# VectorE reads message tiles 2 and 3 between the sums of the second evaluation and its cast

## The chip, the cores and the metric

The program runs on one core of one Trainium2 chip. The core has five engines that run side by side and meet at semaphores: TensorE (PE, matmuls; its weight loads are listed apart as PEld), VectorE (DVE), ScalarE (ACT), GpSimd (POOL) and SyncE (SP), which only issues transfers here. The metric is the device time of one execution in microseconds, lower is better; for the kernel before it is the median of three runs.

## The reference

The input `x` is (16, 1024, 256), 16 independent graphs ("batches" below) of 1024 nodes. Two layers are computed. Layer 0 changes only the first 25 nodes of each graph and is done once, ahead of everything. Layer 1, which takes nearly all of the time, is for each batch:

```
h      = max(layernorm(x), 0)
c      = relu(bn1(conv1d(h, 1 tap)));  xc = relu(bn2(conv1d(c, 17 taps)) + h)
s      = h @ w_se.T + b_se             # 3 columns
A      = exp(-|s_i - s_j|^2) * adj
msg    = relu(h @ w_msg.T + b_msg)
xn     = A @ msg
gi, gh = [xc, xn] @ w_ih.T + b_ih,  h @ w_hh.T + b_hh
r, z   = sigmoid(gi_r + gh_r), sigmoid(gi_z + gh_z)
out    = x + (1 - z) * tanh(gi_n + r * gh_n) + z * h
```

## The kernel before

Channels (256) lie as two chunks of 128 partitions; nodes lie along the free dimension, as two halves of 512 or as eight message tiles of 128. Every factor of a product is split into a high and a low f16 part (`h_hi`, `h_lo` and so on), and each product is three f16 matmuls: high by high, high by low, low by high. ScalarE usually makes the high part, and VectorE or GpSimd the low one, by subtraction.

The 17-tap convolution ("conv2") is done by evaluation at points: VectorE takes the output of the first convolution (`evac`) for one chunk and forms eight weighted sums of its phases in `mix` (15 instructions, all from the helper `combine`, line 1118). That is an *evaluation*; there is one for each of the two chunks. It ends with a cast of the eight rows to f16 (`seq_hi`, line 1159) and a subtraction for the rest (`seq_lo`, line 1161). Both read 2056 elements a partition. TensorE's conv2 of the batch reads them (line 1553) and waits for them by `sum_done`.

The *message* for tile t is a TensorE product of 6 matmuls (line 1458) into one of two PSUM banks, in turn (`bank_msg`). VectorE then reads the bank by two instructions: three columns go to `emb` (line 1171), and 256 to `mf[t % 4]` (line 1174), which increments `msg_f`. ScalarE applies relu to `mf` (line 926), and makes `m_hi` from it (line 929); GpSimd subtracts to get `m_lo` (line 871). Since the banks alternate, TensorE may write tile t only when tile t - 2 has been read: `pe.wait_ge(msg_f, T * b + t - 1)`. `embed` makes from `emb` the two stacks `RS`, `LS` (lines 1202, 1203), which TensorE transposes some steps into conv2 (line 1470).

No scheduler orders the work: each engine runs its own list of instructions, in the order of the Python code. While TensorE computes the gates of batch b (line 1401), the other engines already prepare batch b + 1. At that passage from one batch to the next TensorE's list is: gates HN0, R0, first convolution 0, IN0, first convolution 1, Z0, message tiles 0 and 1, HN1, tiles 2 and 3, R1, tiles 4 and 5, IN1, tiles 6 and 7, Z1; then conv2 of b + 1. VectorE's list there: reset 0, evaluation 0, candidate 0, the first part of evaluation 1 (two sums), message tiles 0 and 1, the rest of evaluation 1 with cast and subtraction, message tiles 2 and 3, difference 0 (line 1340, two instructions), result 0 (lines 1348 and 1350, two each), message tiles 4 and 5, reset 1, candidate 1, tiles 6 and 7, embed, difference 1, result 1. There are 16 batches and 15 passages. Ahead of the first batch, the two evaluations are done one after the other, and all eight message tiles behind them.

Of the kernel before, what the change touches and what calls it, by code (L numbers as in the profile page):

```python
# [22 lines left out]
ALU = mybir.AluOpType  # L23
# [23 lines left out]
def wait(engine, sem, value):  # L47

    if isinstance(value, int) and value <= 0:
        return  # L50
    engine.wait_ge(sem, value)


def build(nc, x, adj_t, adj_head, l0_w1, l0_w2, l0_b1, l0_b2, fusion_w, masks, ones_row, eye_d, weights, cols_d, row_d, out):
    B, N, D = x.shape
    HID = l0_w1.shape[-1]
    C = D // P
# [6 lines left out]
    V = N // FOUR  # L64
# [33 lines left out]
    with ExitStack() as ctx:  # L98
        def sem(name):
            return ctx.enter_context(nc.semaphore(name))  # L100
# [76 lines left out]
        with ExitStack() as l0:  # L177
            def sb(name, shape, dt=F32):
                return l0.enter_context(nc.sbuf_tensor(name, shape, dt))
# [28 lines left out]
            mv0 = sb("mv0", [P, Q, 2])  # L208
            rs0 = sb("rs0", [P, Q])
            at = [C * B * sum(n for _, n in RUN[:g]) for g in range(NG + 1)]  # L210
            aggregated = sb("aggregated", [P, max(at[NG], 2 * Q * D)])
            gT = [aggregated[:, at[g]:at[g + 1]].rearrange("p (c n) -> p c n", c=C) for g in range(NG)]
# [421 lines left out]
        mix = sb("mix", [P, 9, V + 2])  # L634
# [3 lines left out]
        seq_hi = sb("seq_hi", [P, C, len(POINTS), V + 2 * PAD], F16)  # L638
        seq_lo = sb("seq_lo", [P, C, len(POINTS), V + 2 * PAD], F16)
# [53 lines left out]
        pe_c2 = sem("pe_conv2_products")  # L693
# [29 lines left out]
        t_step = sem("t_step")  # L723
        sum_done = sem("sum_done")
# [25 lines left out]
        def bank_msg(b, t):  # L750

            return (4, 5)[t % 2] if b == 0 else (0, 1)[t % 2]
# [19 lines left out]
        PLUS, MINUS, HALVES, ENDS = range(len(GROUPED))  # L772
# [9 lines left out]
        def finished(b, m, group):  # L782

            return len(GROUPED) * (C * b + m) + group + 1

        def summed(b, m, n):

            return STEPS * (C * b + m) + n
# [269 lines left out]
        def _(dve):  # L1058
# [44 lines left out]
            def rows_at(first, apart):  # L1103
                return mix[:, first:first + apart + 1:apart, 0:V + 1]

            def row(n):
                return mix[:, n, 0:V + 1]

            TRANSFORMS = 16

            def evaluate(b, c, part):

                i = C * b + c
                x = evac[:, c]
                now, later = slice(0, V + 1), slice(1, V + 2)

                def combine(dst, one, by, other, op):
                    nc.vector.scalar_tensor_tensor(dst, one, by, other, ALU.mult, op).then_inc(t_step, 1)  # L1118

                def after(n):  # L1120
                    dve.wait_ge(t_step, TRANSFORMS * i + n)

                low, mid, high = x[:, 1:3, now], x[:, 3:5, now], x[:, 1:3, later]
                if part == 0:
                    if c == 0:
                        wait(dve, c2_step, summed(b, 0, 0))
                    else:
                        dve.wait_ge(sum_done, i)
                    dve.wait_ge(act_h1, 6 * b + 3 * c + 3)
                    combine(rows_at(4, 1), x[:, 2:4, later], 1.0, x[:, 0:2, now], ALU.subtract)  # L1130
                    combine(rows_at(6, 1), x[:, 2:4, now], 1.0, x[:, 0:2, later], ALU.subtract)
                    return
                combine(rows_at(0, 1), mid, -4.25, high, ALU.add)
                combine(rows_at(2, 1), mid, -1.25, high, ALU.add)
                after(2)
                combine(rows_at(6, 1), rows_at(6, 1), 5.25, rows_at(4, 1), ALU.add)
                after(3)
                combine(rows_at(0, 1), low, 1.0, rows_at(0, 1), ALU.add)
                after(4)
                combine(rows_at(2, 1), low, 0.25, rows_at(2, 1), ALU.add)  # L1140
                after(5)
                combine(rows_at(5, 3), mid, -5.0, high, ALU.add)
                after(6)
                combine(row(4), row(1), 1.0, row(0), ALU.subtract)
                after(8)
                combine(rows_at(5, 3), low, 4.0, rows_at(5, 3), ALU.add)
                after(9)
                combine(row(1), row(1), 1.0, row(0), ALU.add)
                after(11)
                combine(row(0), row(2), -2.0, row(3), ALU.add)  # L1150
                after(12)
                combine(row(3), row(2), 2.0, row(3), ALU.add)
                after(13)
                combine(row(2), row(5), -0.5, row(8), ALU.add)
                after(14)
                combine(row(5), row(5), 0.5, row(8), ALU.add)
                wait(dve, pe_c2, finished(b - 1, C - 1, ENDS))
                after(15)
                nc.vector.tensor_copy(seq_hi[:, c, :, 1:V + 2], mix[:, 0:8, 0:V + 1]).then_inc(t_step, 1)  # L1159
                after(16)  # L1160
                nc.vector.tensor_tensor(seq_lo[:, c, :, 1:V + 2], mix[:, 0:8, 0:V + 1],  # L1161
                                        seq_hi[:, c, :, 1:V + 2], ALU.subtract).then_inc(sum_done, 1)

            def message(b, ts):
                for t in ts:
                    bank = bank_msg(b, t)
                    if t == 0:
                        wait(dve, act_exp, PIECES * b)
                        wait(dve, stack_done, b)
                    dve.wait_ge(pe_msg, T * b + t + 1)  # L1170
                    nc.vector.scalar_tensor_tensor(emb[:, t, 0:3], ps[:, bank, D:MW], 1.0 / WSCALE, row_b[:, D:MW],
                                                   ALU.mult, ALU.add)
                    wait(dve, pool_mlo, T * b + t - 3)
                    nc.vector.scalar_tensor_tensor(mf[:, t % 4], ps[:, bank, 0:D], 1.0 / WSCALE, row_b[:, 0:D],  # L1174
                                                   ALU.mult, ALU.add).then_inc(msg_f, 1)
# [30 lines left out]
            def body(b, p, q, last):  # L1206
# [121 lines left out]
                def candidate(m):  # L1328
                    for h in range(H):
                        i = 4 * b + 2 * m + h  # L1330
                        dve.wait_ge(pe_in, i + 1)
                        dve.wait_ge(g_rh, i + 1)
                        nc.vector.scalar_tensor_tensor(cand[m][:, h], ps[:, BANK_IN[m][h], :], 1.0 / WSCALE, cand[m][:, h],  # L1333
                                                       ALU.mult, ALU.add).then_inc(g_cand, 1)

                def difference(m):
                    for h in range(H):
                        cut = slice(h * HALF, (h + 1) * HALF)
                        dve.wait_ge(pool_d, 4 * b + 2 * m + h + 1)
                        nc.vector.tensor_tensor(res[:, m, cut], res[:, m, cut], h_lo[:, p, m, cut], ALU.add).then_inc(g_dlo, 1)  # L1340

                def result(m):
                    for h in range(H):
                        i = 4 * b + 2 * m + h
                        cut = slice(h * HALF, (h + 1) * HALF)
                        dve.wait_ge(g_dlo, i + 1)
                        dve.wait_ge(act_z, i + 1)
                        nc.vector.scalar_tensor_tensor(res[:, m, cut], tz[:, h], 1.0, res[:, m, cut], ALU.add, ALU.mult).then_inc(g_mix, 1)
                        dve.wait_ge(g_mix, i + 1)
                        nc.vector.scalar_tensor_tensor(res[:, m, cut], res[:, m, cut], 0.5, cand[m][:, h],  # L1350
                                                       ALU.mult, ALU.add).then_inc(g_res, 1)

                reset(0)
                if not last:
                    evaluate(b + 1, 0, 0)
                    evaluate(b + 1, 0, 1)
                candidate(0)
                if not last:
                    evaluate(b + 1, 1, 0)
                    message(b + 1, (0, 1))  # L1360
                    evaluate(b + 1, 1, 1)
                    message(b + 1, (2, 3))
                difference(0)
                result(0)
                if not last:
# [14 lines left out]
            for c in range(C):  # L1380
                evaluate(0, c, 0)
                evaluate(0, c, 1)
            message(0, range(T))
            embed(0, True)
            batches(dve, body)
            add_rows(B - 1, range(4))

# [307 lines left out]
```

## Time and profile before

| | us |
|---|---|
| median of the runs | 2179.68 |
| lowest and highest | 2178.79, 2181.41 |
| profiled execution, its own time | 2177.79 |
| span of its profile | 2176.0 |
| TensorE busy | 2062.0 (95%) |
| VectorE busy | 1591.1 (73%) |
| ScalarE busy | 867.1 (40%) |
| GpSimd busy | 603.5 (28%) |

The profile is that of one execution. The times in its views count from the first instruction. An engine's instruction is named by the line of the kernel that issued it, its output and its inputs. Instructions on one engine can overlap by some hundredths of a microsecond, since the next one begins while the last one drains; so starts, not ends, tell how far apart they are. A duration includes what an instruction waits for after it has started.

### The profile page before, as it was taken

The page shows a single profiled execution, that of the slowest core. Times are in us where ns is not written, and L with a number is a line of the kernel's source. Part 1 is how long each engine was busy: PE and PEld are TensorE (multiplying, and loading weights), DVE is VectorE, ACT ScalarE, POOL GpSimd, SP SyncE. Part 2 cuts the span into 40 slices and gives each one's busy share as a digit, 9 for nine tenths or more (in the row PEclk, how much of TensorE's full clock was granted, in tenths as well). Part 3 has the DMA queues.
Part 4 walks back from the last instruction along what each step waited for, and adds up shares of the span by engine and source line. Part 5 has one row for each costly group of instructions (what it writes and reads, how often), then busy time and mean ns, then how long its engine had stood idle before and what let it go on. Part 6 is the DMA issues. An engine that isn't in the chain of part 4 may idle for free.

```text
span 2176.0 us, 33725 instructions
## 1 busy us (share of the span) xinstructions
PE 2062.0 (95%) x13076; PEld 1296.8 (60%) x13076; DVE 1591.1 (73%) x3021; ACT 867.1 (40%) x1534; POOL 603.5 (28%) x494
## 2 busy tenths in 40 slices
PE   6529999999999999999999999999999999999998
PEld 5416565564756566474756657475665747565564
DVE  5976776877777687867768687776868777676863
ACT  3315344343434434343434434343343434334341
POOL 3304132242313223231413324131332414132230
PEclk9769999999999999999999999999999999999999
DMA  6111021120202122020312212031211203021020
GB/s 217 58 48 59 30 85 52 49 88 22 95 21 93 44 64 73 30 93 15 96 41 69 69 30 97 11 100 37 73 64 30 98 11 108 29 83 54 26 72 31
DMA packets 68902, 134.00 MB, mean 62 GB/s; under 512 B 8453, under 2 KB 12165, under 8 KB 68741
## 3 DMA queue, kind: packets, MB, share of 16 engines
q1 hardware_dynamic: 66102, 129.22, 18.2%
q10 hardware_dynamic: 2640, 2.62, 0.4%
q8 instruction: 103, 1.69, 0.3%
q14 instruction: 57, 0.47, 0.1%
HBM read 114.58 MB, written 17.24 MB: 61 GB/s over the span
## 4 chain that ended last, share of the span: by engine, by line
PE 70%; DVE 18%; issue 5%; ACT 2%; POOL 0%; DVEq 0%; ACTq 0%
PE ps L1553 27%; PE ps L1401 20%; PE ps L1501 15%; DVE mix L1118 13%; PE ps L1486 3%; PE ps L1458 2%; DVE seq_hi L1159 2%; PE ps L1414 1%; PE ps L1427 1%; DVE a_lo L1333 1%; DVE mf L1174 1%; PE ps L1470 1%; ACT E L942 1%; ACT evac L917 1%; DVE c2f L1100 1%
## 5 line engine op out<-in xcount | busy, mean ns | idle before, releaser
L1553 PE MATMUL ps<-seq_hi,w_hi 128*128 128x256 f16 x1856 | 507.7, 274 | 17.9 <-DVE seq_lo L1161 17.9
L1553 PE MATMUL ps<-seq_lo,w_hi 128*128 128x256 f16 x1856 | 507.2, 273 | 0.0
L1553 PE MATMUL ps<-seq_hi,w_lo 128*128 128x256 f16 x1856 | 506.7, 273 | 0.0
L877 POOL TENSOR_TENSOR a_lo<-E,a_hi 128x512 f16<-128x512 f32 x256 | 338.0, 1323 | 579.5 <-ACT a_hi L951 579.5
L1212 DVE SCALAR_TENSOR_TENSOR E<-E,adj 128x512 f32<-128x512 f32 x256 | 219.8, 864 | 259.8 <-ACT E L942 259.8
L942 ACT ACTIVATE E<-ps,nsq 128x512 f32<-128x512 f32 x256 | 175.9, 687 | 403.2 <-POOL a_lo L877 257.7
L1553 PEld LDWEIGHTS ps<-seq_lo,w_hi 128*128 128x128 f16 x1856 | 181.6, 98 | 65.2 <-issue 0.3
L1553 PEld LDWEIGHTS ps<-seq_hi,w_hi 128*128 128x128 f16 x1856 | 181.0, 98 | 56.7 <-issue 9.5
L884 POOL TENSOR_TENSOR a_hi<-h_hi,a_lo 128x512 f32<-128x512 f16 x32 | 46.8, 1482 | 592.6 <-ACT a_lo L1031 592.6
L1553 PEld LDWEIGHTS ps<-seq_hi,w_lo 128*128 128x128 f16 x1856 | 181.2, 98 | 23.5
L1501 PE MATMUL ps<-a_lo,m_hi 128*128 128x512 f16 x512 | 194.0, 379 | 0.0
L1501 PE MATMUL ps<-a_hi,m_lo 128*128 128x512 f16 x512 | 194.0, 379 | 0.0
L1501 PE MATMUL ps<-a_hi,m_hi 128*128 128x512 f16 x512 | 194.0, 379 | 0.0
L871 POOL TENSOR_TENSOR m_lo<-mf,m_hi 128x256 f16<-128x256 f32 x128 | 113.1, 892 | 281.1 <-ACT m_hi L929 279.5
L951 ACT ACTIVATE a_hi<-E 128x512 f16<-128x512 f32 x256 | 159.4, 623 | 30.0 <-DVE E L1212 22.1
L1118 DVE SCALAR_TENSOR_TENSOR mix<-evac 128x514 f32<-128x514 f32 x160 | 127.5, 838 | 43.9 <-ACT evac L917 43.8
L1401 PE MATMUL ps<-h_hi,w_hi 128*128 128x512 f16 x512 | 152.3, 379 | 3.3 <-ACT evac L917 1.8
L1401 PE MATMUL ps<-h_lo,w_hi 128*128 128x512 f16 x512 | 152.3, 379 | 0.0
L1401 PE MATMUL ps<-h_hi,w_lo 128*128 128x512 f16 x512 | 152.3, 379 | 0.0
L926 ACT ACTIVATE mf<-mf 128x256 f32<-128x256 f32 x128 | 52.4, 409 | 245.3 <-DVE mf L1174 245.3
L1401 PE MATMUL ps<-E,w_hi 128*128 128x512 f16 x384 | 145.5, 379 | 0.0
L1326 DVE SCALAR_TENSOR_TENSOR a_lo<-tr,a_lo 128x512 f32<-128x512 f32 x32 | 20.7, 687 | 138.3 <-ACT tr L1017 138.3
(197 smaller groups left out, 3844.4 us busy)
## 6 DMA issues: line engine op xcount, KB each, us to landing
adj<-in_adj_t SPq DMA_DIRECT2D x256, 256.0 KB, 2.8
xrow<-in_x SPq DMA_DIRECT2D x16, 512.0 KB
tr<-in_x SPq DMA_DIRECT2D x32, 256.0 KB, 3.1
out<-c2f SPq DMA_DIRECT2D x32, 256.0 KB, 2.3
out<-tr SPq DMA_DIRECT2D x32, 256.0 KB, 2.2
xrow<-in_x SPq DMA_DIRECT2D x16, 484.0 KB
c2f<-in_x SPq DMA_DIRECT2D x32, 242.0 KB
w_raw<-in_weights SPq DMA_DIRECT2D x8, 512.0 KB, 4.5
```

What stands on the lines that cost most here:

```text
L871: nc.gpsimd.tensor_tensor(m_lo[:, t], mf[:, t % 4], m_hi[:, t], ALU.subtract).then_inc(pool_mlo, 1)
L877: nc.gpsimd.tensor_tensor(a_lo[:, j % T], E[:, j % 2], a_hi[:, j % T], ALU.subtract).then_inc(pool_alo, 1)
L884: nc.gpsimd.tensor_tensor(res[:, m, h * HALF:(h + 1) * HALF], h_hi[:, p, m, h * HALF:(h + 1) * HALF], cand[m][:, h], ALU.subtract).then_in ...
L926: nc.scalar.activation(mf[:, t % 4], mf[:, t % 4], ACT.Relu).then_inc(act_relu_m, 1)
L942: nc.scalar.activation(E[:, j % 2], ps[:, BANK_DIST[j % 2], :], ACT.Exp, bias=nsq[:, j % T:j % T + 1]).then_inc(act_exp, 1)
L951: nc.scalar.activation(a_hi[:, j % T], E[:, j % 2], ACT.Copy).then_inc(act_ahi, 1)
L1118: nc.vector.scalar_tensor_tensor(dst, one, by, other, ALU.mult, op).then_inc(t_step, 1)
L1212: nc.vector.scalar_tensor_tensor(E[:, j % 2], E[:, j % 2], ASCALE, adj[:, j % ADJ_RING], ALU.mult, ALU.mult).then_inc(a_done, 1)
L1401: out_ins[h] = nc.tensor.matmul(ps[:, bank, :], wt, v(h), start=(start and n == 0), stop=(stop and n == 2))
L1486: nc.tensor.matmul(ps[:, BANK_DIST[j % 2], :], LT[:, t * P:(t + 1) * P], RT[:, h * HALF:(h + 1) * HALF], start=True, stop=True).then_inc(p ...
L1501: ins = nc.tensor.matmul(ps[:, BANK_NMP[h][d], :], w[:, t, cut], v[:, t], start=(t == 0 and n == 0), stop=(t == T - 1 and n == 2))
L1553: ins = nc.tensor.matmul(ps[:, group, at:at + V], w[:, col:col + P], v[:, k, row, shift:shift + V], start=(first_one and i == 0), stop=(la ...
```

## The change

The cast and the subtraction that end an evaluation are moved out of its second part into a third one, a function of its own, `split_evaluated`. Ahead of the first batch and for evaluation 0 the third part is called right behind the second. For evaluation 1 in the passages the call stands behind `message(b + 1, (2, 3))`. All waits are those of before.

```diff
+            def split_evaluated(i, b, c):
+
+                wait(dve, pe_c2, finished(b - 1, C - 1, ENDS))
+                dve.wait_ge(t_step, TRANSFORMS * i + 15)
+                nc.vector.tensor_copy(seq_hi[:, c, :, 1:V + 2], mix[:, 0:8, 0:V + 1]).then_inc(t_step, 1)
+                dve.wait_ge(t_step, TRANSFORMS * i + 16)
+                nc.vector.tensor_tensor(seq_lo[:, c, :, 1:V + 2], mix[:, 0:8, 0:V + 1],
+                                        seq_hi[:, c, :, 1:V + 2], ALU.subtract).then_inc(sum_done, 1)
...
+                if part == 2:
+                    split_evaluated(i, b, c)
                     return
...
                 combine(row(5), row(5), 0.5, row(8), ALU.add)
-                wait(dve, pe_c2, finished(b - 1, C - 1, ENDS))
-                after(15)
-                nc.vector.tensor_copy(seq_hi[:, c, :, 1:V + 2], mix[:, 0:8, 0:V + 1]).then_inc(t_step, 1)
-                after(16)
-                nc.vector.tensor_tensor(seq_lo[:, c, :, 1:V + 2], mix[:, 0:8, 0:V + 1],
-                                        seq_hi[:, c, :, 1:V + 2], ALU.subtract).then_inc(sum_done, 1)
...
                     evaluate(b + 1, 0, 0)
                     evaluate(b + 1, 0, 1)
+                    evaluate(b + 1, 0, 2)
                 candidate(0)
                 if not last:
                     evaluate(b + 1, 1, 0)
                     message(b + 1, (0, 1))
                     evaluate(b + 1, 1, 1)
                     message(b + 1, (2, 3))
+                    evaluate(b + 1, 1, 2)
                 difference(0)
                 result(0)
...
             for c in range(C):
                 evaluate(0, c, 0)
                 evaluate(0, c, 1)
+                evaluate(0, c, 2)
```

VectorE's list in the first passage, before, from the last five sums of evaluation 1 to result 0. Line 1118 is a sum, 1159 the cast, 1161 the subtraction, 1171 and 1174 read a message tile (2, then 3), 1340 is difference 0, 1348 and 1350 are result 0:

```order
L1118 SCALAR_TENSOR_TENSOR mix<-mix 128x257 [waits t_step] x5
L1159 CAST seq_hi<-mix 128x8x257 [waits t_step,pe_conv2_products]
L1161 TENSOR_TENSOR seq_lo<-mix,seq_hi 128x8x257 [waits t_step]
L1171 SCALAR_TENSOR_TENSOR emb<-ps,row_b 128x3 [waits pe_msg]
L1174 SCALAR_TENSOR_TENSOR mf<-ps,row_b 128x256 [waits pool_mlo]
L1171 SCALAR_TENSOR_TENSOR emb<-ps,row_b 128x3 [waits pe_msg]
L1174 SCALAR_TENSOR_TENSOR mf<-ps,row_b 128x256 [waits pool_mlo]
L1340 TENSOR_TENSOR a_hi<-a_hi,h_lo 128x512 [waits pool_d] x2
L1348 SCALAR_TENSOR_TENSOR a_hi<-a_lo,a_hi 128x512 [waits act_z,g_dlo]
L1350 SCALAR_TENSOR_TENSOR a_hi<-a_hi,a_lo 128x512 [waits g_mix]
```

The same place of VectorE's list now. The lines are those of the changed file: 1127 for 1118, 1177 and 1180 for 1171 and 1174, 1115 and 1117 for 1159 and 1161, 1346, 1354 and 1356 for 1340, 1348 and 1350:

```order
L1127 SCALAR_TENSOR_TENSOR mix<-mix 128x257 [waits t_step] x5
L1177 SCALAR_TENSOR_TENSOR emb<-ps,row_b 128x3 [waits pe_msg]
L1180 SCALAR_TENSOR_TENSOR mf<-ps,row_b 128x256 [waits pool_mlo]
L1177 SCALAR_TENSOR_TENSOR emb<-ps,row_b 128x3 [waits pe_msg]
L1180 SCALAR_TENSOR_TENSOR mf<-ps,row_b 128x256 [waits pool_mlo]
L1115 CAST seq_hi<-mix 128x8x257 [waits t_step,pe_conv2_products]
L1117 TENSOR_TENSOR seq_lo<-mix,seq_hi 128x8x257 [waits t_step]
L1346 TENSOR_TENSOR a_hi<-a_hi,h_lo 128x512 [waits pool_d] x2
L1354 SCALAR_TENSOR_TENSOR a_hi<-a_lo,a_hi 128x512 [waits act_z,g_dlo]
L1356 SCALAR_TENSOR_TENSOR a_hi<-a_hi,a_lo 128x512 [waits g_mix]
```

The four instructions on tiles 2 and 3 have moved in front of the cast and the subtraction; nothing else in the row has moved, and no wait is new.

TensorE's list, before, at the end of gate R1 (line 1401) and at message tile 4 (line 1458), whose first matmul waits until tile 2 has been read:

```order
L1401 MATMUL ps<-RT,w_lo 128x512
L1401 MATMUL ps<-E,w_lo 128x512
L1458 MATMUL ps<-w_hi,h_hi 128x259 [waits msg_f]
L1458 MATMUL ps<-w_lo,h_hi 128x259
L1458 MATMUL ps<-w_hi,h_lo 128x259
```

The same place now, with the changed file's lines 1410 and 1467:

```order
L1410 MATMUL ps<-RT,w_lo 128x512
L1410 MATMUL ps<-E,w_lo 128x512
L1467 MATMUL ps<-w_hi,h_hi 128x259 [waits msg_f]
L1467 MATMUL ps<-w_lo,h_hi 128x259
L1467 MATMUL ps<-w_hi,h_lo 128x259
```

TensorE's list is as it was, but for the line numbers. The same holds for the other engines.

## Rows read from the trace of the kernel before

**Rows 1.** The page's head: span, then busy time and share by engine.

```profile
span 2176.0 us, 33725 instructions
...
PE 2062.0 (95%) x13076; PEld 1296.8 (60%) x13076; DVE 1591.1 (73%) x3021; ACT 867.1 (40%) x1534; POOL 603.5 (28%) x494
```

**Rows 2.** The page's chain that ended last, shares by engine.

```profile
PE 70%; DVE 18%; issue 5%; ACT 2%; POOL 0%; DVEq 0%; ACTq 0%
```

**Rows 3.** TensorE's waits: line, releaser, us in total, times, longest.

```profile
PE ps L1458 <- DVE mf L1174: 17.4, 15, 1.5
...
PE ps L1427 <- DVE c2f L1100: 3.2, 16, 0.4
```

**Rows 4.** TensorE's timeline, message tile 4 of three passages: start, duration, idle before.

```profile
279.98 0.28 PE L1458 MATMUL ps<-w_hi,h_hi 128*128 128x259 f16 x1 [1.15 <-DVE mf L1174]
...
1284.74 0.28 PE L1458 MATMUL ps<-w_hi,h_hi 128*128 128x259 f16 x1 [1.15 <-DVE mf L1174]
...
2038.04 0.28 PE L1458 MATMUL ps<-w_hi,h_hi 128*128 128x259 f16 x1 [1.14 <-DVE mf L1174]
```

**Rows 5.** One batch: length, busy PE, PEld, DVE, ACT, POOL; granted clock, DMA.

```profile
1112.00:1238.00 126.00, 124.67 (x801) 77.70 (x800) 94.52 (x182) 52.13 (x94) 35.59 (x29) 1.00 0.18 59
```

**Rows 6.** TensorE's timeline in the passage at 1159 us.

```profile
1149.99 0.28 PE L1458 MATMUL ps<-w_hi,h_lo 128*128 128x259 f16 x1
...
1157.66 0.38 PE L1401 MATMUL ps<-E,w_lo 128*128 128x512 f16 x1
1159.19 0.28 PE L1458 MATMUL ps<-w_hi,h_hi 128*128 128x259 f16 x1 [1.15 <-DVE mf L1174]
...
1165.71 0.27 PE L1458 MATMUL ps<-w_hi,h_hi 128*128 128x259 f16 x1
```

**Rows 7.** VectorE's timeline in the same passage.

```profile
1152.80 2.26 DVE L1118 SCALAR_TENSOR_TENSOR mix<-mix 128x257 f32<-128x257 f32 x5
1155.16 1.23 DVE L1159 CAST seq_hi<-mix 128x2056 f16<-128x2056 f32 x1
1156.43 2.30 DVE L1161 TENSOR_TENSOR seq_lo<-mix,seq_hi 128x2056 f16<-128x2056 f32 x1
1158.65 0.15 DVE L1171 SCALAR_TENSOR_TENSOR emb<-ps,row_b 128x3 f32<-128x3 f32 x1
1158.72 0.41 DVE L1174 SCALAR_TENSOR_TENSOR mf<-ps,row_b 128x256 f32<-128x256 f32 x1
...
1159.44 1.28 DVE L1340 TENSOR_TENSOR a_hi<-a_hi,h_lo 128x512 f32<-128x512 f32 x2
1160.65 1.16 DVE L1348 SCALAR_TENSOR_TENSOR a_hi<-a_lo,a_hi 128x512 f32<-128x512 f32 x1
1161.84 1.04 DVE L1350 SCALAR_TENSOR_TENSOR a_hi<-a_hi,a_lo 128x512 f32<-128x512 f32 x1
1162.81 0.68 DVE L1348 SCALAR_TENSOR_TENSOR a_hi<-a_lo,a_hi 128x512 f32<-128x512 f32 x1
1163.52 0.69 DVE L1350 SCALAR_TENSOR_TENSOR a_hi<-a_hi,a_lo 128x512 f32<-128x512 f32 x1
...
1164.20 0.41 DVE L1174 SCALAR_TENSOR_TENSOR mf<-ps,row_b 128x256 f32<-128x256 f32 x1
...
1173.41 0.18 DVE L1203 TENSOR_SCALAR LS<-part 128x24 bf16<-128x24 bf16 x1
```

**Rows 8.** The chain in order of time, where conv2 begins: start, duration.

```profile
1174.99 2.30 PE ps L1553 x21
```

**Rows 9.** ScalarE's timeline: `m_hi` of tile 2.

```profile
1159.61 0.42 ACT L929 ACTIVATE m_hi<-mf 128x256 f16<-128x256 f32 x1
```

**Rows 10.** GpSimd's timeline: `m_lo` of tiles 2 and 3.

```profile
1160.11 2.23 POOL L871 TENSOR_TENSOR m_lo<-mf,m_hi 128x256 f16<-128x256 f32 x2 [10.53 <-ACT m_hi L929]
```

**Rows 11.** Lines 871 and 1161: count, duration least/median/most in ns, first and last start.

```profile
L871 POOL TENSOR_TENSOR m_lo<-mf,m_hi x128: 667/730/1156, 165.4 to 2048.4; 128x256 f16<-128x256 f32 x128
...
L1161 DVE TENSOR_TENSOR seq_lo<-mix,seq_hi x32: 2299/2301/2302, 145.2 to 2035.3; 128x2056 f16<-128x2056 f32 x32
```

More of the change, by code:

```diff
@@ L1131, in evaluate @@
                     combine(rows_at(6, 1), x[:, 2:4, now], 1.0, x[:, 0:2, later], ALU.subtract)
+                    return
+                if part == 2:
+                    split_evaluated(i, b, c)
                     return
```

## The prediction

> **What bounds the kernel now.** I read the page's head first: TensorE is busy 2062.0 of 2176.0 us, 95%, VectorE 73% [rows 1]. The chain that ended last says the same, PE 70%, but gives DVE 18% [rows 2]: somewhere VectorE sets TensorE's pace. The third view is the list of TensorE's own waits. Most of its entries occur once or twice, in the start-up ahead of the batches. One repeats: matmuls of line 1458 (the message product) wait for VectorE's `mf` write, 15 times, 17.4 us in all, 1.5 us at most; the other repeating one, line 1427, is 3.2 us in 16 [rows 3]. There are 16 batches and so 15 passages from one to the next; the wait stands at the same point of each, the first at 279.98 and the last at 2038.04 us, 1.14 or 1.15 us long in these, 15 of the kind in all [rows 4]. So what this edit can give lies in those 15 places, and I follow one, around 1159 us. TensorE's granted clock is 1.00 through the batch around it (full, the 2.4 GHz level) [rows 5], so the stall has no cost in clock either.
>
> **The passage, row by row.** TensorE's product for message tile 4 writes the bank from which VectorE reads tile 2 (`pe.wait_ge(msg_f, T*b+t-1)`). The last matmul of the gate in front starts at 1157.66; they come 0.22 apart, so tile 4 could start at 1157.88. It starts at 1159.19 [rows 6]: the stall from start to start is 1.31 us (the view's 1.15 subtracts the modelled tail of the matmul before). VectorE's `mf` of tile 2 runs 1158.72 + 0.41 = 1159.13, and 0.06 later TensorE goes on [rows 6, 7]. Why is tile 2 read so late? TensorE finished tiles 2 and 3 by 1149.99 + 0.28 = 1150.27 [rows 6], but VectorE does the sums of the second evaluation (five last ones 1152.80 to 1155.06), the cast (1155.16, 1.23) and the difference `seq_lo` (1156.43, 2.30) first [rows 7].
>
> **The change, part by part.**
>
> 1. *First batch*: the cast and `seq_lo` are only in a function of their own and follow the sums directly as before. 0 us.
> 2. *First evaluation of each passage*: the same, 0 us.
> 3. *Tiles 2 and 3 ahead of the cast*, in 15 passages: no instruction is added or removed; four small ones (two `emb`, two `mf`) trade places with two long ones. From the first `emb` to the next foreign instruction these four take 1159.44 - 1158.65 = 0.79 us, both of them starts in [rows 7]. A VectorE instruction that needn't wait starts about 0.07 before the end of the one ahead, as `emb` does in front of the `mf` pair (1158.65, against 1156.43 + 2.30 = 1158.73). So `emb` 2 starts at 1155.06 - 0.07 = 1154.99, `mf` 2 at 1155.06 and ends at 1155.47. Its wait for the product is long met. **TensorE's stall at tile 4 goes whole**: 2.4 us of cover remain (1155.53 against 1157.88).
> 4. *The cast waits behind them*: it starts at 1154.99 + 0.79 = 1155.78, 0.62 later than now, since the 0.10 us bubble after the last sum (cast at 1155.16, sum's end 1155.06) is now filled by work that doesn't need that sum, and 0.07 overlaps. `seq_lo` starts 1.27 later, 1157.05, and the next instruction 2.22 after that, 1159.27 in place of 1159.44: VectorE gains 0.17. Who waits for `seq_lo`? TensorE's conv2, which begins behind the last gate at 1174.99 [rows 8], 15 us after `seq_lo` ends: that is the cover. If the products of tiles 2 and 3 came late, cast, `seq_lo` and all behind would queue on the message; they are there 4.5 us ahead.
> 5. *What is late next*: tile 6, whose product waits for `mf` 4 in the same way. Now it starts without a wait at 1165.71 [rows 6]; 1.31 earlier is 1164.40. `mf` 4 now runs at 1164.20 [rows 7], so it would release TensorE at 1164.20 + 0.41 + 0.06 = 1164.67; less the 0.17 of step 4, 1164.50. TensorE loses 0.10 there. Net per passage 1165.71 - 1164.50 = **1.21 us**, provided VectorE's row from `seq_lo` to `mf` 4 stays as long as it is.
> 6. *Does it?* ScalarE's `m_hi` of tile 2 ends at 1159.61 + 0.42 = 1160.03 [rows 9]; GpSimd's subtraction `m_lo` begins at 1160.11 [rows 10], 1.39 after `mf` started. All that moves with `mf`, so `m_lo` 2 is issued at 1155.06 + 1.39 = 1156.45: in the cast instead of the result's instructions. Now: a GpSimd subtraction and a VectorE instruction with two SBUF inputs don't run together. `m_lo` 2 and 3 take 2.23 together, where one alone takes 0.67 [rows 10, 11], and line 1348 takes 1.16 and line 1350 1.04 where the same lines take 0.68 and 0.69 a moment later, alone [rows 7]: 0.48 and 0.35, together 0.83 us on VectorE per passage. The pattern: the GpSimd instruction that has waited gets in at the end of VectorE's, and the next VectorE one waits. After the change `m_lo` 2 waits out the cast and goes ahead of `seq_lo`, which starts 0.04 after the cast's end as line 1350 starts 0.03 after the end of 1348: 0.35. `m_lo` 3 waits out `seq_lo` and goes ahead of line 1340, which follows at an overlap like line 1348: 0.48. Sum 0.83, the same as goes away. I take a net of 0. No `seq_lo` of the trace is touched by GpSimd (all 32 take 2.30) [rows 11], so the price is bounded from both sides: none, -0.83, `mf` 4 releases at 1163.67, no stall at all, gain 1.31; or each `m_lo` holds VectorE for its whole 0.67: 1.34 - 0.83 = +0.51, release at 1165.01, gain 0.70. I stay at 1.21, as the two rows nearest to it are of the same pair of engines 4 us away.
> 7. *Other queues*: ScalarE's work on tiles 2 and 3, and what it evacuates from the second gates behind them, comes earlier; its readers on VectorE stand in a row that is full anyway, so nothing is gained by it. SP's queue is not passed by anything. The last write of the stacks ends at 1173.41 + 0.18 = 1173.59 [rows 7], before conv2 even starts, and TensorE transposes them some steps into conv2: arriving 1.2 earlier, it still finds them.
>
> The Trainium skill, SBUF — State Buffer, § Who interferes with whom, speaks against this change: the port pair of VectorE and GpSimd is an exclusive lock, whoever issues first holds it for the whole instruction and the other "fully blocks", and both a cast in a two-port mode and a subtraction with two SBUF inputs take part. The rows above agree that they exclude each other, but charge 0.48 and 0.35, not a whole GpSimd instruction; by the page taken literally the sum is rival B's.
>
> **The sum.** 15 x 1.21 = 18.2 us. The profiled execution took 2177.79 (span 2176.0 and 1.8 around it); 2159.6. The median of the runs, 2179.68, lies 1.9 above it, so 2161.5 us, -0.8%. The rest of the batch is TensorE with nothing that repeats but 0.2 us at line 1427, so the gain isn't given back there.
>
> **Rivals.**
> - B, *dearer collisions*: each `m_lo` blocks VectorE for the whole of its 0.67. Gain 0.70 a passage, 10.5 us, 2169.2. For it: longer instructions stand behind the lock now. Against: both observed collisions cost less.
> - C, *no change*: TensorE's wait moves to tile 6 entire, or wasn't for tile 2. It takes `mf` 4 1.2 us later than step 5; against it the 0.06 us between `mf` 2's end and tile 4's start in all passages. 2179.7.
> - D, *slower*: `m_lo` 2 and 3 each shut VectorE out for their long form, 1.15 us, as the lock changes hands at both ends of `seq_lo`: 2.30 - 0.83 = +1.47, release of tile 6 at 1165.97, 0.26 after today's start, 15 x 0.26 = +3.9, 2183.6. It decides from 2.04 us of collisions a passage on. For it: 1.156 is the longest `m_lo` that does occur [rows 11]. Against: that figure holds GpSimd's own waiting.
>
> **How the numbers follow.** Forecast 0.78 (its own range 2158 to 2166), B 0.13, C 0.05, D 0.04. What tells a change of this kernel from none is about 0.2%, 4.4 us: faster 0.91 (forecast and B), same 0.05, slower 0.04. The range holds both bounds of step 6, 2160.0 and 2169.2, with some 3 us for line 1427's waits vanishing or a new one and for the spread of the runs (2178.79 to 2181.41): 2157 to 2172.
>
> **What would show it.** In the changed profile: no wait of the message product at tile 4; a small one (0.1 us, in all about 1.5) at tile 6; the cast right behind the `mf` pair; `seq_lo` about 2.65 instead of 2.30 and the first line-1340 instruction 1.16; lines 1348 and 1350 at 0.68; a batch of 124.3 us, from 125.55 now (1284.74 - 1159.19 [rows 4, 6]). The prediction is wrong if tile 6 waits over 0.6 us, if `seq_lo` exceeds 3 us, or if another TensorE wait appears once a batch.

## The result, and the profile after

The changed kernel takes 2161.91 us (median of four runs, 2160.22 to 2162.91); the kernel before, beside it, 2179.26. The ratio is 0.9915, 95% interval 0.9903 to 0.9927: faster by 0.85%. The forecast was 2161.5 within 2157 to 2172.

The page's head and its chain, which answer to [rows 1, 2]:

```profile
span 2158.4 us, 33614 instructions
...
PE 2057.2 (95%) x12965; PEld 1297.8 (60%) x13076; DVE 1591.1 (74%) x3021; ACT 867.1 (40%) x1534; POOL 627.2 (29%) x494
...
PE 84%; DVE 4%; ACT 3%; issue 2%; POOL 1%; another core or an unknown queue 1%; ACTq 0%; DVEq 0%
```

The span is 17.6 us shorter, VectorE is busy for exactly as long as before (1591.1), and the chain has left it: 4% in place of 18%. GpSimd is "busy" 23.7 us more; that is waiting, as shown below.

The list of TensorE's waits, in the stretch from 300 to 2000 us, which holds tile 4 of 13 passages, first of the kernel before, then of the changed one (line, releaser, us in total, times, longest):

```profile
PE ps L1458 <- DVE mf L1174: 15.2, 13, 1.5
PE ps L1427 <- DVE c2f L1100: 2.6, 14, 0.2
```

```profile
PE ps L1436 <- DVE c2f L1100: 2.6, 14, 0.2
PE ps L1467 <- DVE mf L1180: 0.3, 1, 0.3
```

Thirteen waits of the message product have shrunk to one of 0.3; the wait for `c2f` is what it was. TensorE's timeline in the same passage as in [rows 6], at tile 4 and at tile 6 of the changed kernel:

```profile
1149.27 0.38 PE L1410 MATMUL ps<-E,w_lo 128*128 128x512 f16 x1
1149.48 0.27 PE L1467 MATMUL ps<-w_hi,h_hi 128*128 128x259 f16 x1
...
1155.78 0.38 PE L1410 MATMUL ps<-E,w_lo 128*128 128x512 f16 x1
1156.09 0.28 PE L1467 MATMUL ps<-w_hi,h_hi 128*128 128x259 f16 x1
```

Tile 4 starts 0.21 us after the gate's last matmul, the distance at which matmuls follow each other anyway; before it was 1.53. Tile 6 starts 0.31 after it, that is 0.10 late.

VectorE's timeline there, against [rows 7] (line 1115 is the cast, 1117 `seq_lo`, 1180 `mf`, 1346 difference 0, 1354 and 1356 result 0):

```profile
1144.41 2.26 DVE L1127 SCALAR_TENSOR_TENSOR mix<-mix 128x257 f32<-128x257 f32 x5
1146.59 0.15 DVE L1177 SCALAR_TENSOR_TENSOR emb<-ps,row_b 128x3 f32<-128x3 f32 x1
1146.66 0.41 DVE L1180 SCALAR_TENSOR_TENSOR mf<-ps,row_b 128x256 f32<-128x256 f32 x1
...
1147.39 1.22 DVE L1115 CAST seq_hi<-mix 128x2056 f16<-128x2056 f32 x1
1148.64 2.65 DVE L1117 TENSOR_TENSOR seq_lo<-mix,seq_hi 128x2056 f16<-128x2056 f32 x1
1151.22 1.76 DVE L1346 TENSOR_TENSOR a_hi<-a_hi,h_lo 128x512 f32<-128x512 f32 x2
1152.90 0.68 DVE L1354 SCALAR_TENSOR_TENSOR a_hi<-a_lo,a_hi 128x512 f32<-128x512 f32 x1
1153.61 0.69 DVE L1356 SCALAR_TENSOR_TENSOR a_hi<-a_hi,a_lo 128x512 f32<-128x512 f32 x1
...
1155.62 0.42 DVE L1180 SCALAR_TENSOR_TENSOR mf<-ps,row_b 128x256 f32<-128x256 f32 x1
```

A *collision* below is a VectorE instruction with two SBUF inputs and a GpSimd subtraction that are ready at the same time: they don't run together, and the one that comes second shows it in its duration. `seq_lo` takes 2.65 instead of 2.30, the pair of line 1346 1.76 instead of 1.28, and lines 1354 and 1356 are back at 0.68 and 0.69: the collisions have changed places, +0.35 and +0.48 here, -0.48 and -0.35 there. `mf` 4 ends at 1155.62 + 0.42 = 1156.04, and tile 6 starts 0.05 later. GpSimd's side (`m_lo` 2 and 3, against 2.23 in [rows 10]):

```profile
1148.05 3.77 POOL L871 TENSOR_TENSOR m_lo<-mf,m_hi 128x256 f16<-128x256 f32 x2 [6.86 <-ACT m_hi L929]
```

The pair is issued inside the cast, goes in behind it, and its second half waits out `seq_lo`: 3.77 us, of which two thirds are waiting. The profile lists no instruction that waits for it.

To compare kernels more finely than by their run times I use the *batch time*: the start of the first evaluation's `seq_lo` in the first passage and in the last, 14 batches apart. For the changed kernel these are

```profile
261.62 2.30 DVE L1117 TENSOR_TENSOR seq_lo<-mix,seq_hi 128x2056 f16<-128x2056 f32 x1
...
2002.66 2.30 DVE L1117 TENSOR_TENSOR seq_lo<-mix,seq_hi 128x2056 f16<-128x2056 f32 x1
```

so (2002.66 - 261.62) / 14 = 124.36 us; in the kernel before they stand at 261.5 and 2019.58, 125.58 us. The difference is 1.22 us a batch. The batch time leaves out the start-up, which differs by 3.8 us between two executions of the changed kernel alone (this first `seq_lo` at 261.62 and at 265.40; from 260.93 to 265.64 over the profiles below). It also leaves out the end. It takes in one irregular passage, the seventh of the 15, in which VectorE's first sum starts 0.35 us late. Where that delay reaches TensorE (the kernel before, the changed one, tile 2 alone, tiles between cast and `seq_lo`, the kernel before with the memset) it adds about 0.35 / 14 = 0.02 us to the batch time. In the two profiles with one VectorE instruction more it doesn't occur, and in the others tile 6 has slack for it.

### The profile page after: what moved, and what is told of

Read it like the earlier page. It is cut to its first block, busy times and chain, and to the rows that moved or that the text cites. A ratio compares the mean times of both kernels' runs of the same rounds, so it can differ in the third digit from the quotient of the medians.

```text
span 2158.4 us, 33614 instructions
## 1 busy us (share of the span) xinstructions
PE 2057.2 (95%) x12965; PEld 1297.8 (60%) x13076; DVE 1591.1 (74%) x3021; ACT 867.1 (40%) x1534; POOL 627.2 (29%) x494
## 4 chain that ended last, share of the span: by engine, by line
PE 84%; DVE 4%; ACT 3%; issue 2%; POOL 1%; another core or an unknown queue 1%; ACTq 0%; DVEq 0%
PE ps L1410 37%; PE ps L1562 24%; PE ps L1510 15%; PE ps L1467 4%; DVE mix L1127 2%; PE ps L1423 1%; PE ps L1495 1%; POOL a_lo L877 1%; PE ps L1436 1%; ACT E L942 1%; ACT LT L936 1%; ACT a_hi L951 1%; DVE c2f L1100 0%; PE ps L1479 0%
## 5 line engine op out<-in xcount | busy, mean ns | idle before, releaser
L871 POOL TENSOR_TENSOR m_lo<-mf,m_hi 128x256 f16<-128x256 f32 x128 | 136.2, 1073 | 254.9 <-ACT m_hi L929 253.3
```

Source lines behind the costliest of these rows:

```text
L871: nc.gpsimd.tensor_tensor(m_lo[:, t], mf[:, t % 4], m_hi[:, t], ALU.subtract).then_inc(pool_mlo, 1)
```

## The experiments

**The theory**: TensorE is let go bank by bank; a message tile may start when VectorE has read the tile two before it, and nothing else in the passage holds TensorE. After the change tiles 4 and 5 are free and tile 6 is 0.10 us late. **Rival 1**: the gain comes from ScalarE and GpSimd getting their message work earlier. **Rival 2**: it comes from, or is limited by, the collisions of VectorE and GpSimd.

All results in one table; the batch time is from the profile, the ratio from the timed runs against the kernel before, beside them. The rows up to tiles 4 and 5 behind `seq_lo` are of one chip, the next four of another and the last of a third; the kernel before had medians of 2179.61, 2179.45 and 2179.27 there, so across these groups compare the ratios or the batch times:

| kernel | median us | ratio, 95% interval | batch time, us | against the changed one |
|---|---|---|---|---|
| before (beside the first four) | 2179.61 | | 125.58 | +1.22 |
| changed, again | 2162.18 | 0.9918 [0.9905, 0.9932] | 124.36 | 0 |
| tile 2 alone ahead of the cast | 2178.16 | 0.9992 [0.9983, 1.0001] | 125.47 | +1.11 |
| split behind tiles 4 and 5 | 2159.37 | 0.9904 [0.9890, 0.9917] | 124.24 | -0.12 |
| tiles 4 and 5 behind `seq_lo` | 2160.12 | 0.9908 [0.9893, 0.9924] | 124.24 | -0.12 |
| tiles between cast and `seq_lo` | 2165.30 | 0.9934 [0.9920, 0.9949] | 124.55 | +0.19 |
| changed, memset for `m_lo` 2, 3 | 2161.06 | 0.9914 [0.9900, 0.9929] | 124.24 | -0.12 |
| before, memset for `m_lo` 2, 3 | 2179.78 | 1.0001 [0.9991, 1.0010] | 125.59 | +1.23 |
| changed, one instruction more | 2169.75 | 0.9958 [0.9943, 0.9973] | 124.93 | +0.57 |
| before, one instruction more | 2179.69 | 0.9999 [0.9989, 1.0009] | 125.57 | +1.21 |

**The changed kernel again.**

> The changed kernel once more, timed beside the three others of this group. Both theories: 17 to 18 us under the kernel before. It is the base for the differences below, which are too small to be taken across chips.

2162.18 us, the same batch time to 0.001 us: the base for the others holds.

**Only tile 2 ahead of the cast.**

```diff
-                    message(b + 1, (2, 3))
+                    message(b + 1, (2,))
                     evaluate(b + 1, 1, 2)
+                    message(b + 1, (3,))
```

> Only tile 2 is read ahead of the cast; tile 3 is read behind the subtraction. Theory (TensorE is let go bank by bank, by the reading of the tile two before): tile 4 starts without a wait, but tile 5 needs tile 3, which VectorE reads at about 1159.30 + 0.41 + 0.06 = 1159.77 on the time scale of the kernel before, while TensorE would want it at 1158.55: a wait of 1.2 us, merely moved from tile 4 to tile 5. Gain 0.1 us a passage, 1 to 2 us in all, about 2178. Rival (the gain comes from ScalarE and GpSimd getting their message work earlier, not from the bank): half of the work is earlier, so half of the gain, about 2170.

2178.16 us, a gain of 0.11 us a batch. TensorE's timeline at tiles 4 and 5:

```profile
1157.27 0.38 PE L1411 MATMUL ps<-E,w_lo 128*128 128x512 f16 x1
1157.48 0.27 PE L1468 MATMUL ps<-w_hi,h_hi 128*128 128x259 f16 x1
...
1158.04 0.28 PE L1468 MATMUL ps<-w_hi,h_lo 128*128 128x259 f16 x1
1159.35 0.28 PE L1468 MATMUL ps<-w_hi,h_hi 128*128 128x259 f16 x1 [1.04 <-DVE mf L1180]
```

Tile 4 now starts at once, and tile 5, 0.67 us on, waits 1.31 - 0.11 = 1.20 from start to start. The tile that the profile of the kernel before named was the first of two that came late together; curing it alone moves the wait by one tile. Rival 1 expected half of the gain here and is out: ScalarE and GpSimd did get tile 2 earlier.

**The split behind tiles 4 and 5.**

```diff
                     message(b + 1, (2, 3))
-                    evaluate(b + 1, 1, 2)
                 difference(0)
                 result(0)
                 if not last:
                     message(b + 1, (4, 5))
+                    evaluate(b + 1, 1, 2)
```

> The cast and the subtraction of the second evaluation stand still later, behind the reading of tiles 4 and 5. Theory: tile 6, the next one late (0.10 us after the change), is let go about 3.5 us earlier and waits no more; 15 x 0.10 = 1.5 us under the changed kernel, and no more than that, as TensorE then has no wait in the gates. seq_lo ends near 1167, still 6 us ahead of conv2. On VectorE the collisions return to lines 1354 and 1356 (0.48 and 0.35) and two new ones come up at seq_lo (0.35) and reset 1 (0.48), all hidden. Rival (the collisions with GpSimd are what the order is about): two more of them than in the changed kernel, 0.83 us a passage more, 12 us slower than the changed kernel.

2159.37 us, and 0.12 us a batch less, so 1.8 us in 15 passages. TensorE at tile 6:

```profile
1154.07 0.38 PE L1410 MATMUL ps<-E,w_lo 128*128 128x512 f16 x1
1154.29 0.27 PE L1467 MATMUL ps<-w_hi,h_hi 128*128 128x259 f16 x1
```

It follows at 0.22: the 0.10 is gone. VectorE carries two collisions more, as expected:

```profile
1146.88 1.16 DVE L1354 SCALAR_TENSOR_TENSOR a_hi<-a_lo,a_hi 128x512 f32<-128x512 f32 x1
1148.08 1.04 DVE L1356 SCALAR_TENSOR_TENSOR a_hi<-a_hi,a_lo 128x512 f32<-128x512 f32 x1
...
1152.42 2.65 DVE L1117 TENSOR_TENSOR seq_lo<-mix,seq_hi 128x2056 f16<-128x2056 f32 x1
1155.00 1.75 DVE L1332 SCALAR_TENSOR_TENSOR cand_m<-tr,cand_m 128x512 f32<-128x512 f32 x2
```

Over the passage VectorE loses 0.48 + 0.35 + 0.35 + 0.48 = 1.66 us where it loses 0.83 in the changed kernel. None of it reaches TensorE: readings of tiles 4 to 7 stand behind these instructions, but they still come before TensorE wants the bank (in the stretch from 300 to 2000 us no wait for `mf` is left). Rival 2 expected 12 us more. That the gain is 0.12 and not 0.10 is the seventh passage, whose 0.35 us no longer reaches TensorE either.

**Tiles 4 and 5 directly behind `seq_lo`.**

```diff
                     message(b + 1, (2, 3))
                     evaluate(b + 1, 1, 2)
+                    message(b + 1, (4, 5))
                 difference(0)
                 result(0)
-                if not last:
-                    message(b + 1, (4, 5))
```

> Tiles 4 and 5 are read directly behind the subtraction, ahead of difference 0 and result 0. Theory: as in the other late form, no wait at tile 6, 1.5 us under the changed kernel. VectorE must wait for no product: tile 4 is ready at 1158.6 and tile 5 at 1159.3, and VectorE gets to them at 1159.6 and 1160.0. One more collision than in the changed kernel (seq_lo 0.35, then lines 1354 and 1356 with m_lo 4 and 5), hidden. Rival: the extra collision shows in the time, 5 us or more over the changed kernel.

2160.12 us and the same batch time as the last one, 124.24. VectorE has one collision more than in the changed kernel, as expected: `seq_lo` 2.65, line 1354 1.15 and line 1356 1.04, together 0.35 + 0.47 + 0.35 = 1.17 us against 0.83. The rival expected 5 us or more over the changed kernel for it. Two quite different orders that both read tile 4 early end at the same batch: what remains is TensorE's own work and the 0.2 us for `c2f`.

**Tiles 2 and 3 between the cast and the subtraction.**

```diff
-            def split_evaluated(i, b, c):
+            def split_evaluated(i, b, c, between=lambda: None):
...
                 nc.vector.tensor_copy(seq_hi[:, c, :, 1:V + 2], mix[:, 0:8, 0:V + 1]).then_inc(t_step, 1)
+                between()
                 dve.wait_ge(t_step, TRANSFORMS * i + 16)
...
-                    message(b + 1, (2, 3))
-                    evaluate(b + 1, 1, 2)
+                    split_evaluated(C * (b + 1) + 1, b + 1, 1, lambda: message(b + 1, (2, 3)))
```

> Tiles 2 and 3 are read between the cast and the subtraction. Theory: mf 2 is read at 1156.39 + 0.41, still 1 us before TensorE wants tile 4, so no wait there. m_lo 2 is issued inside seq_lo, which it can't touch any more (2.30 again), and goes ahead of the first line of difference 0 (0.48); m_lo 3 goes ahead of the second (0.48 at most, 0.35 at least). mf 4 is let go at about 1164.7 against the wanted 1164.40: a wait of 0.2 to 0.3 us at tile 6 where the changed kernel has 0.10. 1.5 to 3 us over the changed kernel. Rival (the bubble and the collisions count for nothing, the order alone does): the same time as the changed kernel.

2165.30 us, +0.19 us a batch, 2.8 us in 15, inside what was expected. VectorE and TensorE:

```profile
1152.45 2.29 DVE L1118 TENSOR_TENSOR seq_lo<-mix,seq_hi 128x2056 f16<-128x2056 f32 x1
1154.66 2.24 DVE L1347 TENSOR_TENSOR a_hi<-a_hi,h_lo 128x512 f32<-128x512 f32 x2
...
1159.54 0.41 DVE L1181 SCALAR_TENSOR_TENSOR mf<-ps,row_b 128x256 f32<-128x256 f32 x1
```

```profile
1159.53 0.38 PE L1410 MATMUL ps<-E,w_lo 128*128 128x512 f16 x1
1160.01 0.28 PE L1467 MATMUL ps<-w_hi,h_hi 128*128 128x259 f16 x1
```

`seq_lo` is untouched, and both instructions of difference 0 are hit: 2.24 - 1.28 = 0.96 = 2 x 0.48. Tile 6 starts 0.48 - 0.22 = 0.26 late, where 0.2 to 0.3 was worked out. The 0.19 us a batch has two parts: the collisions take 0.96 in place of 0.83, and the 0.10 us bubble between the last sum and the cast is back. So what VectorE loses, collisions included, does cost TensorE time as soon as the reading behind it is the late one; the experiment doesn't price a collision by itself.

**A memset in place of GpSimd's subtraction for tiles 2 and 3**, in the changed kernel and in the one before. The low part of `m` is left out for these two tiles from the second batch on.

```diff
+                    if b > 0 and t in (2, 3):
+                        nc.gpsimd.memset(m_lo[:, t], 0.0).then_inc(pool_mlo, 1)
+                        continue
                     nc.gpsimd.tensor_tensor(m_lo[:, t], mf[:, t % 4], m_hi[:, t], ALU.subtract).then_inc(pool_mlo, 1)
```

> The changed kernel with GpSimd's subtraction for message tiles 2 and 3 replaced by a memset from the second batch on (the low part of these two tiles is left out), so that no GpSimd instruction reads SBUF there. Theory: seq_lo goes back to 2.30 and the pair of line 1346 to 1.28, mf 4 comes 0.8 us earlier, the wait at tile 6 (0.10) vanishes, and the time falls by 1.5 us and no more. Rival (collisions price the change): it falls by 0.83 x 15 = 12 us.

> The kernel before with the same memset in place of the subtraction for tiles 2 and 3. Theory: lines 1348 and 1350 fall to 0.68 and 0.69, and the time stays as it is (2178 to 2180), because the wait at tile 4 stands ahead of these collisions and mf 4 isn't late. Rival (the change won by moving the collisions): a large part of the 17 us shows here as well.

In the changed kernel, 0.12 us a batch less, no more than tile 6's delay (0.10, and the seventh passage's 0.35 once), though VectorE has lost all 0.83 us of the collisions with `m_lo` 2 and 3:

```profile
1151.63 2.30 DVE L1120 TENSOR_TENSOR seq_lo<-mix,seq_hi 128x2056 f16<-128x2056 f32 x1
1153.85 1.28 DVE L1349 TENSOR_TENSOR a_hi<-a_hi,h_lo 128x512 f32<-128x512 f32 x2
```

In the kernel before, 2179.78 against 2179.45 beside it and a batch of 125.59: nothing. There too the collisions are gone, and the wait at tile 4 stands as it was:

```profile
1163.45 0.68 DVE L1351 SCALAR_TENSOR_TENSOR a_hi<-a_lo,a_hi 128x512 f32<-128x512 f32 x1
1164.17 0.69 DVE L1353 SCALAR_TENSOR_TENSOR a_hi<-a_hi,a_lo 128x512 f32<-128x512 f32 x1
```

```profile
1161.99 0.28 PE L1461 MATMUL ps<-w_hi,h_hi 128*128 128x259 f16 x1 [1.14 <-DVE mf L1177]
```

Rival 2 is out as the source of the gain: 0.83 us of VectorE time a passage is worth 0.12 in one kernel and 0 in the other. As a limit it is worth that 0.12.

**One VectorE instruction more ahead of tile 4's reading**, in both kernels.

```diff
+        spare = keep("spare", [P, HALF], F32)
...
                 if not last:
+                    nc.vector.tensor_tensor(spare[:], h_hi[:, p, 0, 0:HALF], h_lo[:, p, 0, 0:HALF], ALU.add)
                     message(b + 1, (4, 5))
```

> The changed kernel with one more VectorE instruction (128 x 512, result unused, about 0.6 us from start to start) between result 0 and the reading of tile 4, in each passage. Theory: tile 6 is already 0.10 us late, so all of it reaches TensorE: a wait of 0.7 us at tile 6, 15 x 0.6 = 9 us over the changed kernel, about 2171. Rival (VectorE still has slack there, the 0.10 us is only the trace's grain): under 3 us.

> The kernel before with the same extra VectorE instruction at the same place. Theory: there mf 4 has 1.0 us to spare (it could let TensorE go at 1164.67, tile 6 starts at 1165.71), so 0.6 us costs nothing: the time of the kernel before within 2 us. Rival (VectorE is the pace at both places): 9 us over the kernel before.

The added instruction in the changed kernel, and TensorE at tile 6:

```profile
1161.18 0.68 DVE L1375 TENSOR_TENSOR spare<-h_hi,h_lo 128x512 f32<-128x512 f16 x1
```

```profile
1161.42 0.38 PE L1412 MATMUL ps<-E,w_lo 128*128 128x512 f16 x1
1162.32 0.28 PE L1469 MATMUL ps<-w_hi,h_hi 128*128 128x259 f16 x1 [0.53 <-DVE mf L1181]
```

Tile 6 starts 0.90 - 0.22 = 0.68 late, and a batch is 0.57 us longer. The late seventh passage is missing from this profile; with its 0.02 the difference is 0.59, the whole 0.6 (a regular batch, from tile 4 to tile 4, takes 1280.05 - 1155.11 = 124.94 us against 1273.82 - 1149.48 = 124.34). In the kernel before the same instruction changes a batch by -0.01 us, or +0.01 with the seventh passage counted alike: nothing. The place had 1.0 us to spare there and has none now: the change spent VectorE's slack ahead of tile 6 on TensorE's stall at tile 4.

## Why the prediction was right

- *Steps 1 and 2, no cost ahead of the first batch and at evaluation 0*: in the first passage the cast starts 0.10 behind the last sum of evaluation 0 and `seq_lo` 1.27 behind the cast, before (260.23, 261.50) as after (260.35, 261.62). Right. The start of `seq_lo` itself, 0.12 later, says little, as it moves by 3.8 us between executions.
- *Step 3, the stall at tile 4 goes whole*: 1.31 us from start to start before, 0 after. Right, and the experiment with tile 2 alone shows that it took both tiles.
- *Step 4, VectorE gains 0.17 and `seq_lo` has cover*: from the first `emb` to `mf` 4 it is 1155.62 - 1146.59 = 9.03 us; by the prediction's own figures 1164.03 - 1154.99 = 9.04. Nothing waits for `seq_lo` in the passages; even 5.5 us later against tile 4, behind tiles 4 and 5, it holds nothing up.
- *Step 5, tile 6 loses 0.10, net 1.21 a passage*: 0.10 (0.30 or 0.31 from start to start against 0.22, in 14 of the 15 passages) and 1.22; from tile 4 to tile 4 of two regular passages 125.55 - 124.34 = 1.21.
- *Step 6, the collisions*: 0.35 on `seq_lo` (2.65), 0.48 on line 1346 (1.76 for the pair), none on result 0. To 0.01 us, though no `seq_lo` had ever collided in the trace of before. What carried it was not the place but the rule read off two rows: a GpSimd instruction that is already waiting goes in between two VectorE ones, and VectorE pays 0.48 if its instruction had overlapped the one before, 0.35 if it started just behind its end.
- *Step 7, the other queues*: from 300 to 2000 us no TensorE wait is new once a batch; the one for `c2f` is 2.6 us in 14 before and after.
- The Trainium skill, SBUF — State Buffer, § Who interferes with whom, has the loser block for the whole of the other's instruction. The traces agree that the two exclude each other, and measure less than the whole 0.67 us for VectorE, 0.35 to 0.48, in five different orders. Rival B, which took the whole, would have been 7 us too slow.
- *Rivals C and D*: neither's condition came about. The collisions with `m_lo` 2 and 3 were 0.83 us in the passage, against the 2.04 from which D decides.
- *The sum*: 15 x 1.22 = 18.3 us by batch time; the span fell by 17.6 and the median by 17.4. The traces show where the 0.7 between 18.3 and 17.6 went: 0.12 ahead of the first passage, and 0.58 behind tile 6 of the last one (2176.0 - 2044.57 = 131.4 us to the end before, 2158.4 - 2026.43 = 132.0 after). At the very end TensorE transposes the last output, after it has stood idle for 3.4 us. Its first eight weight loads there, before and after:

```profile
2169.22 0.86 PEld L1427 LDWEIGHTS ps<-eye,a_hi 128*128 128x128 f32 x8 [3.91 <-DVE a_hi L1350]
```

```profile
2151.08 1.57 PEld L1436 LDWEIGHTS ps<-eye,a_hi 128*128 128x128 f32 x8 [3.91 <-DVE a_hi L1356]
```

TensorE's granted clock over them was 1.00 before (2169.22 to 2170.30) and 0.50, the 1.2 GHz level, after (2151.00 to 2152.20); in the kernel before it fell only ahead of the next eight. VectorE's first copy of the result out of PSUM starts 1.16 us behind the first weight load in place of 0.69. The longer end is also in the profiles of the changed kernel again, of tile 2 alone and of tiles between cast and `seq_lo`, and not in the other six, four of them forms of the changed kernel; what decides it isn't shown. The forecast had no term for the end or for another start-up, and put the kernel before at 2179.68 where its four runs have 2179.26. These two errors, of 0.9 and 0.4 us, point opposite ways: that the median hit to 0.4 us is in part luck, the 1.21 a passage is not.

Two signs that were to show it were put wrongly. The wait at tile 6 was to appear in the view of waits with some 1.5 us in all; among TensorE's matmuls it does not appear, except for the passage with 0.3. A delay of 0.10 hides under the modelled tail of the matmul ahead (0.38 against a distance of 0.22) and must be read from starts; among the waits of TensorE's weight loads it does show, with 5.7 us in 13 (21.5 before). And nothing was said of GpSimd's own price, 3.77 us in place of 2.23 for its pair, 23.7 us more busy time in all; it happened to be free. That was luck, since the prediction didn't ask who reads `m_lo`.

A version that beats both is among the runs: with the cast and the subtraction behind tiles 4 and 5, 2159.37 us, 0.9904 of the kernel before. Its step over the changed kernel is -0.12 us a batch in the profile; the intervals of the two ratios overlap, and of the 2.8 us between the medians only 1.8 is batch time (the changed kernel's profiles have the longer end as well), so its size rests on the batch time.

## What to carry to other kernels

Where two engines hand a buffer of two banks to and fro, ask of each product which reading lets it go, and follow the next two or three readings as well: the wait that the profile names can be only the first in line, as here, and curing it alone may move it by one. Put the short readings that another engine waits for ahead of long work that has slack, and check that the long work is wanted late (here 15 us). An instruction's worth is that of the first release behind it: the same 0.6 us cost 0 in one order and its full length in the other.

## What the runs showed of the hardware

- The price of a collision between a VectorE instruction with two SBUF inputs and a waiting GpSimd subtraction of 0.67 us (128 x 256) was regular enough here to be added up: 0.48 us on a VectorE instruction that follows its predecessor by overlap, 0.35 on one that starts 0.03 to 0.04 after its predecessor's end. 0.96 for two in a row. No cast was lengthened in these traces; GpSimd waited for the cast.
- With a longer GpSimd instruction the price was higher. In the last batch of the kernel before, two GpSimd instructions of 128 x 512 (2.28 us together) stand ahead of difference 0; VectorE's pair starts 0.08 us behind the start of the second and takes 2.23 us in place of 1.28, 0.95 more:

```profile
2136.07 2.28 POOL L884 TENSOR_TENSOR a_hi<-h_hi,a_lo 128x512 f32<-128x512 f16 x2 [25.04 <-ACT a_lo L1031]
```

```profile
2137.27 2.23 DVE L1340 TENSOR_TENSOR a_hi<-a_hi,h_lo 128x512 f32<-128x512 f32 x2 [1.43 <-POOL a_hi L884]
```

- The 0.83 us that the prediction followed are not all of VectorE's collisions in a passage. The sums of evaluation 1 meet GpSimd's `a_hi` and `m_lo` 0 and 1: four of them took 1.66, 0.85, 1.16 and 1.16 us where 0.68 is the rule, 2.1 us in all, in the kernel before (1144.7 to 1150.1 us) and in the changed one alike. They cancel in the comparison.
- A GpSimd subtraction of 0.67 us that met a long VectorE instruction waited for all that was left of it: its pair took 3.77 us across the cast and `seq_lo`.
- In both kernels one passage of the 15, the seventh, is 0.35 us late from the start: VectorE's first sum there starts at 1005.75 in the kernel before, 0.46 us after ScalarE's output is complete (1004.51 + 0.78), where it is 0.10 elsewhere. It costs TensorE 0.34 at tile 4 in the kernel before (the 1.5 in [rows 3]) and 0.34 at tile 6 in the changed one, and nothing where tile 6 has slack. It is absent from the two profiles with one VectorE instruction more. Its cause isn't known.
